# Third stage of an adaLN retention kernel: layer norm of the next chunk written ahead of this chunk's output on VectorE, projections two chunks ahead on TensorE

## The chip, the cores and the metric

One Trainium2 chip, all 8 cores. The batch has 8 sequences, and each core computes one of them with the same program; the cores exchange nothing. The metric is the device time of the slowest core, in microseconds (us).

## What is computed

```python
mod = (silu(c) @ wmod)            # sa, ca, ga, sb, cb, gb: six rows of 1024 for each sequence
ga, gb: sign kept, magnitude at least 0.25
h = layernorm(x) * (1 + ca) + sa
q, k, v = h @ W_q.T, h @ W_k.T, h @ W_v.T           # 16 heads of 64
attn = (q k^T) * gamma_h ** (t - s) / 8  for t >= s
y = groupnorm of (attn @ v), over one head's 64 x 2048 values
x = x + ga * (y @ W_o.T)
h = layernorm(x) * (1 + cb) + sb
s = h @ Win + bin                 # 64 columns
g = sum over 16 of relu(s * W1 + b1) * W2, + b2
x = x + gb * (g @ Wout + bout)
```

x is 8 x 2048 x 1024, float32.

## The kernel before

The work has three stages. The first makes the modulation rows and the transposed bf16 weights. The second goes through the sequence in 16 chunks of 128 positions (retention: a masked part inside the chunk and a running state), and leaves y as bf16 in the SBUF tile `ybf`. A short middle part finishes the group norm's statistics and folds them, ga and cb into the weights `wt_o`, `windup` and a few small tiles. The third stage, the one that the change touches, goes through the 16 chunks again; a chunk is called tau in the code and t here.

All engines have a program written out by hand, in order, with semaphores. Every VectorE operation goes through the helper at L192, so VectorE rows have that line. For a chunk t the third stage does this, and the short names are used from here on:

- **load(t)**: GpSimd's queue, L842, brings the 128 x 1024 block of x into `xa[t%2]`. For t >= 2 it waits until store(t-2) has landed, since that reads the same buffer.
- **A(t)**: TensorE, `p3_A`, L651 and L655, y @ W_o.T for the chunk into `ps01` in two halves of 512 columns. Each half has eight matmuls and one that adds a row. There is one `ps01`: each half waits until x2h(t-1) has read it.
- **x2h(t)**: VectorE, two operations of 512 columns, `x2` = `ps01` + `xa`. They wait for load(t) and A(t). The trace writes `x<-ps,xa`, since buffer numbers are left out.
- **sq(t)**: ScalarE, L757, squares `x2` into `sqs`.
- **statistics**: VectorE, two row sums and three small operations; then the root on ScalarE (L759); then on VectorE the reciprocal and **h(t)**, the normalised chunk in bf16.
- **T(t)**: SyncE's queue, L474, transposes h(t) to `hT[t%2]` by DMA.
- **s(t)**: TensorE, L667, eight matmuls with `windup` into `psS2`.
- **relu(t)**: ScalarE, L769, eight operations.
- **g(t)**: TensorE, L675, eight matmuls; **gb(t)**: ScalarE, L776, a copy of it; **Y(t)**: TensorE, L683 and L685, four matmuls into `psY`.
- **out(t)**: VectorE, `xa` = `psY` + `x2`. It overwrites the buffer that load(t) filled.
- **store(t)**: SyncE's queue, L480, writes `xa` to the output.

The orders in which each engine's program has them: ScalarE sq, root, relu, gb of one chunk, then the next. SyncE T(t), store(t), T(t+1), store(t+1). GpSimd load after load. VectorE x2h(t) to h(t), out(t), x2h(t+1). TensorE A(0), then for each t A(t+1), s(t), g(t), Y(t).

Of the kernel before, what the change touches and what calls it, by code (L numbers as in the profile page):

```python
# [13 lines left out]
NCH = T // C  # L14
# [37 lines left out]
def build_nc():  # L52
# [131 lines left out]
    with nc.Block() as block:  # L184
        @block.vector
        def _(v):
            vn = [0]

            def vop(name, *a, mark=None, **kw):
                if vn[0] > 0:  # L190
                    v.wait_ge(S["vp"], vn[0])
                ins = getattr(v, name)(*a, **kw)  # L192
                vn[0] += 1
                ins.then_inc(S["vp"], 1)
                if mark is not None:
                    vpos[mark] = vn[0]
                return ins
# [54 lines left out]
            for c in range(KB_NCH):  # L252
                p = c % 2
# [130 lines left out]
                    windup_sb[:, 128 * dc:128 * (dc + 1)], cbT_sb[:, dc:dc + 1],  # L384
                    mark=("wfold" if dc == NDC - 1 else None))

            for tau in range(NCH):
                p = tau % 2
                v.wait_ge(S[f"s_xr{p}"], 16 * (tau // 2 + 1))
                v.wait_ge(S["t_A"], 2 * tau + 1)  # L390
                vop("scalar_tensor_tensor", x2[p][:, 0:512], ps01[:, 0:512], 1.0,
                    xa[p][:, 0:512], ALU.mult, ALU.add, mark=("x2h", tau, 0))
                v.wait_ge(S["t_A"], 2 * tau + 2)
                vop("scalar_tensor_tensor", x2[p][:, 512:1024], ps01[:, 512:1024], 1.0,
                    xa[p][:, 512:1024], ALU.mult, ALU.add, mark=("x2h", tau, 1))
                vpos[("x2", tau)] = vpos[("x2h", tau, 1)]
                v.wait_ge(S["sc_sq"], 17 + tau)
                vop("tensor_scalar", sqs[:], sqs[:], 1.0, None, ALU.mult, ALU.add,
                    accum_out=xsq[:, tau:tau + 1])
                vop("tensor_scalar", sqs[:], x2[p][:], 1.0, None, ALU.mult, ALU.add,  # L400
                    accum_out=xsum[:, tau:tau + 1])
                vop("tensor_scalar_mul", mu[:, tau:tau + 1], xsum[:, tau:tau + 1],
                    1.0 / D, mark=("mu", NCH + tau))
                vop("tensor_mul", mu2[:, tau:tau + 1], mu[:, tau:tau + 1],
                    mu[:, tau:tau + 1])
                vop("scalar_tensor_tensor", var[:, tau:tau + 1], xsq[:, tau:tau + 1],
                    1.0 / D, mu2[:, tau:tau + 1], ALU.mult, ALU.subtract,
                    mark=("var", NCH + tau))
                v.wait_ge(S["sc_rho"], 17 + tau)
                vop("reciprocal", rho[:, tau:tau + 1], rho[:, tau:tau + 1])  # L410
                v.wait_ge(S[f"s_hT{p}"], 16 * (8 + tau // 2))
                vop("tensor_scalar", htl[p][:], x2[p][:], mu[:, tau:tau + 1],
                    rho[:, tau:tau + 1], ALU.subtract, ALU.mult, mark=("hA", NCH + tau))
                vpos[("h", NCH + tau)] = vpos[("hA", NCH + tau)]
                v.wait_ge(S["t_o"], tau + 1)
                vop("scalar_tensor_tensor", xa[p][:], psY[:], 1.0, x2[p][:],
                    ALU.mult, ALU.add, mark=("out", tau))

        @block.sync
        def _(s):  # L420
# [64 lines left out]
        def _(t):  # L485
# [21 lines left out]
            for c in range(KB_NCH):  # L507
                p = c % 2
# [137 lines left out]
            def p3_A(tau):  # L646
                for hf in range(2):
                    if tau >= 1:
                        t.wait_ge(S["vp"], vpos[("x2h", tau - 1, hf)])
                    for dj in range(8):  # L650
                        t.matmul(ps01[:, 512 * hf:512 * (hf + 1)],  # L651
                                 ybf[:, 1024 * tau + 128 * dj:1024 * tau + 128 * (dj + 1)],
                                 wt["o"][:, 1024 * dj + 512 * hf:1024 * dj + 512 * (hf + 1)],
                                 start=(dj == 0), stop=False)
                    mm = t.matmul(ps01[:, 512 * hf:512 * (hf + 1)], ones_sb[0:1, :],  # L655
                                  row2_sb[0:1, 512 * hf:512 * (hf + 1)], start=False, stop=True)
                    mm.then_inc(S["t_A"], 1)

            def p3_ffn(tau):
                p = tau % 2  # L660
                t.wait_ge(S[f"s_hT{p}"], 16 * (8 + tau // 2 + 1))
                if tau == 0:
                    t.wait_ge(S["vp"], vpos["wfold"])
                if tau >= 1:
                    t.wait_ge(S["sc_hp"], tau)
                for dc in range(NDC):
                    mm = t.matmul(psS2[:, 0:128], windup_sb[:, 128 * dc:128 * (dc + 1)],  # L667
                                  hT[p][:, 128 * dc:128 * (dc + 1)],
                                  start=(dc == 0), stop=(dc == NDC - 1))
                mm.then_inc(S["t_s"], 1)  # L670
                t.wait_ge(S["sc_hp"], tau + 1)
                if tau >= 1:
                    t.wait_ge(S["sc_g"], tau)
                for j in range(8):
                    mm = t.matmul(psS3[0:64, 0:128], dg_sb[:, 64 * j:64 * (j + 1)],  # L675
                                  qtm[p][:, 128 * j:128 * (j + 1)],
                                  start=(j == 0), stop=(j == 7))
                mm.then_inc(S["t_g"], 1)
                t.wait_ge(S["sc_g"], tau + 1)
                if tau >= 1:  # L680
                    t.wait_ge(S["vp"], vpos[("out", tau - 1)])
                for hf in range(2):
                    t.matmul(psY[:, 512 * hf:512 * (hf + 1)], gb1[p][:],  # L683
                             wout_sb[0:64, 512 * hf:512 * (hf + 1)], start=True, stop=False)
                    mm = t.matmul(psY[:, 512 * hf:512 * (hf + 1)], ones_sb[0:1, :],  # L685
                                  bf_sb[0:1, 512 * hf:512 * (hf + 1)], start=False, stop=True)
                mm.then_inc(S["t_o"], 1)

            p3_A(0)
            for tau in range(NCH):  # L690
                if tau + 1 < NCH:
                    p3_A(tau + 1)
                p3_ffn(tau)

        @block.scalar
        def _(sc):
# [197 lines left out]
```

## Time and profile before

| | |
|---|---|
| time, median of 3 runs | 984.47 us (983.17 to 985.49) |
| time of the profiled execution | 982.82 us |
| its span, slowest core (core 3) | 981.3 us |
| spans of the 8 cores | 969.0 to 981.3 us |
| TensorE matmul busy | 484.2 us, 49% of the span |
| VectorE busy | 377.2 us, 38% |
| ScalarE busy | 215.1 us, 22% |
| mean busy share of the 16 DMA engines, GB/s | 42% (24.0 + 18.2, the two main queues), 75 |

The profile covers the slowest core alone. The span is from its first to its last instruction and the time of the execution has 1.5 us around it. The profile gives a busy time to each engine, the chain of work that ended last, groups of instructions by line, and the waits with the engine that ended them. No engine is busy for more than half of the span. The granted clock is given as a share of full speed. Rows say "idle before" for the time the engine stood still, with what ended it.

### The profile page before, as it was taken

The page shows a single profiled execution, that of the slowest core. Times are in us where ns is not written, and L with a number is a line of the kernel's source. Part 1 is how long each engine was busy: PE and PEld are TensorE (multiplying, and loading weights), DVE is VectorE, ACT ScalarE, POOL GpSimd, SP SyncE. Part 2 cuts the span into 40 slices and gives each one's busy share as a digit, 9 for nine tenths or more (in the row PEclk, how much of TensorE's full clock was granted, in tenths as well). Part 3 has the DMA queues.
Part 4 walks back from the last instruction along what each step waited for, and adds up shares of the span by engine and source line. Part 5 has one row for each costly group of instructions (what it writes and reads, how often), then busy time and mean ns, then how long its engine had stood idle before and what let it go on. Part 6 is the DMA issues. An engine that isn't in the chain of part 4 may idle for free.

```text
span 981.3 us, 8263 instructions; the slowest of 8 cores (969.0 to 981.3 us)
## 1 busy us (share of the span) xinstructions
PE 484.2 (49%) x2526; PEld 209.8 (21%) x2526; DVE 377.2 (38%) x673; ACT 215.1 (22%) x339; POOL 42.8 (4%) x74
## 2 busy tenths in 40 slices
PE   0000131167764865687777676445544545444541
PEld 0000000022332322343333343111111211111210
DVE  0000012335557555656666664433322233322232
ACT  2000001213323131334334412012113112113111
POOL 6000000000000000000000000000000000000000
PEclk9999975578867787877888977575776556765565
DMA  7999999935434253212333221002221112221121
GB/s 104 112 105 96 154 175 135 184 66 96 95 68 75 55 97 64 54 33 58 80 57 72 58 55 22 0 24 64 74 65 54 54 62 73 70 64 53 54 69 38
DMA packets 124415, 73.36 MB, mean 75 GB/s; under 512 B 105312, under 2 KB 117650, under 8 KB 124116
## 3 DMA queue, kind: packets, MB, share of 16 engines
q0 software_dynamic: 20400, 39.26, 24.0%
q1 hardware_dynamic: 103972, 33.58, 18.2%
q8 instruction: 21, 0.34, 0.1%
q14 instruction: 22, 0.18, 0.1%
HBM read 60.62 MB, written 16.78 MB: 79 GB/s over the span
## 4 chain that ended last, share of the span: by engine, by line
DVE 31%; PE 19%; SPq 16%; DMA 13%; issue 9%; ACT 8%; POOL 1%; DVEq 1%; ACTq 0%; POOLq 0%
SPq L428 16%; PE ps L540 9%; DVE sqs L192 8%; DMA kfm<-ktm 5%; DMA hT<-h 5%; ACT qtm L769 5%; DVE st L192 5%; DVE h L192 5%; DMA wsc<-wq 2%; DVE x L192 2%; DVE ktm L192 2%; DVE xa L192 2%; DVE ysumc L192 2%; PE psY L683 2%; PE psY L685 2%
## 5 line engine op out<-in xcount | busy, mean ns | idle before, releaser
L496 PE MATMUL ps<-wmsl,silb_sb 128*1 128x512 bf16 x96 | 37.2, 556 | 159.7 <-DMA wmsl<-wmod 159.7
L651 PE MATMUL ps<-wt_o,ybf 128*128 128x512 bf16 x256 | 89.9, 514 | 32.8 <-DVE x L192 32.8
L192 DVE SCALAR_TENSOR_TENSOR xa<-psY,x 128x1024 f32<-128x1024 f32 x16 | 19.6, 1224 | 187.6 <-PE psY L685 187.6
L540 PE MATMUL ps<-wt_q,hT 128*128 128x512 bf16 x256 | 83.5, 499 | 16.6 <-DMA hT<-h 16.6
L769 ACT ACTIVATE qtm<-psS,b1pp_sb,wp_sb 128x128 bf16<-128x128 f32 x128 | 46.4, 468 | 93.0 <-PE psS L667 93.0
L540 PE MATMUL ps<-wt_k,hT 128*128 128x512 bf16 x256 | 59.5, 387 | 10.4 <-DVE qtm L192 10.4
L192 DVE CAST mrow_sb<-ps 1x512 bf16<-1x512 f32 x12 | 8.1, 679 | 137.4 <-PE ps L496 136.7
L540 PE MATMUL ps<-wt_v,hT 128*128 128x512 bf16 x256 | 59.4, 379 | 0.0
L192 DVE TENSOR_TENSOR st<-psS,mask_sb 128x512 bf16<-128x512 f32 x64 | 44.3, 692 | 36.9 <-PE psS L564 31.4
L718 ACT ACT_TABLE_LOAD x16 | 20.5, 1283 | 156.8 <-DVE var L192 156.8
L704 ACT ACT_TABLE_LOAD x16 | 20.5, 1283 | 155.7 <-DVE ktm L192 155.7
L667 PE MATMUL psS<-hT,windup 128*128 128x128 bf16 x128 | 14.6, 285 | 77.7 <-DMA hT<-h 77.7
L192 DVE TENSOR_SCALAR_CACHE_REDUCE sqs<-sqs 128x1024 bf16<-128x1024 bf16 x32 | 39.0, 1220 | 25.6 <-ACT sqs L757 22.3
L496 PEld LDWEIGHTS ps<-wmsl,silb_sb 128*1 128x1 bf16 x96 | 9.5, 107 | 180.1 <-issue 177.4
L651 PEld LDWEIGHTS ps<-wt_o,ybf 128*128 128x128 bf16 x256 | 28.4, 121 | 86.4 <-issue 77.1
L192 DVE TENSOR_TENSOR qtm<-ps,tabq 128x512 bf16<-128x512 f32 x32 | 22.1, 692 | 63.7 <-PE ps L540 62.2
L564 PE MATMUL psS<-qfm,kfm 64*128 64x128 bf16 x256 | 23.6, 232 | 44.0 <-DMA kfm<-ktm 24.7
L540 PEld LDWEIGHTS ps<-wt_q,hT 128*128 128x128 bf16 x256 | 30.0, 123 | 66.2 <-issue 53.9
L675 PE MATMUL psS<-qtm,dg 128*64 128x128 bf16 x128 | 16.5, 311 | 52.8 <-ACT qtm L769 52.8
L757 ACT ACTIVATE sqs<-x 128x1024 bf16<-128x1024 f32 x16 | 16.9, 1056 | 109.3 <-DVE x L192 109.3
L714 ACT ACTIVATE sqs<-xa 128x1024 bf16<-128x1024 f32 x16 | 16.9, 1055 | 105.0 <-DMA xa<-x 105.0
L540 PEld LDWEIGHTS ps<-wt_k,hT 128*128 128x128 bf16 x256 | 24.9, 99 | 43.5 <-issue 15.9
(133 smaller groups left out, 630.5 us busy)
## 6 DMA issues: line engine op xcount, KB each, us to landing
xa<-x POOLq DMA_DIRECT2D x32, 512.0 KB, 3.6
wmsl<-wmod POOLq DMA_DIRECT2D x12, 1024.0 KB, 12.3
out<-xa SPq DMA_DIRECT2D x16, 512.0 KB, 2.8
wsc<-wq POOLq DMA_DIRECT2D x1, 2048.0 KB, 24.3
wsc<-wk POOLq DMA_DIRECT2D x1, 2048.0 KB, 42.8
wsc<-wv POOLq DMA_DIRECT2D x1, 2048.0 KB, 62.9
wsc<-wo POOLq DMA_DIRECT2D x1, 2048.0 KB, 81.6
mask_sb<-c_mask POOLq DMA_DIRECT2D x1, 512.0 KB, 3.8
```

Of the source, the lines that this page charges most:

```text
L192: ins = getattr(v, name)(*a, **kw)
L428: s.dma_start_transpose(dst, wsc[i][128 * oc:128 * (oc + 1), :]).then_inc(S[f"s_wt{nm}"], 16)
L496: mm2 = t.matmul(ps4[0:1, :], silb_sb[:, dc:dc + 1], wmsl[:, 512 * dc:512 * (dc + 1)], start=(dc == 0), stop=(dc == NDC - 1))
L540: mm = t.matmul(ps01[:, 512 * hf:512 * (hf + 1)], hT[p][:, 128 * dc:128 * (dc + 1)], wt[nm][:, 1024 * dc + 512 * hf:1024 * dc + 512 * (hf ...
L564: mm = t.matmul(psS[:, 128 * r:128 * (r + 1)], kfm[p][64 * gg:64 * (gg + 1), 128 * jj:128 * (jj + 1)], qfm[p][64 * gg:64 * (gg + 1), 128 * ...
L651: t.matmul(ps01[:, 512 * hf:512 * (hf + 1)], ybf[:, 1024 * tau + 128 * dj:1024 * tau + 128 * (dj + 1)], wt["o"][:, 1024 * dj + 512 * hf:10 ...
L683: t.matmul(psY[:, 512 * hf:512 * (hf + 1)], gb1[p][:], wout_sb[0:64, 512 * hf:512 * (hf + 1)], start=True, stop=False)
L685: mm = t.matmul(psY[:, 512 * hf:512 * (hf + 1)], ones_sb[0:1, :], bf_sb[0:1, 512 * hf:512 * (hf + 1)], start=False, stop=True)
L704: sc.activation(tabq[p][:], lng_sb[:], AF.Exp, bias=0.0, scale=tvec_sb[:, c:c + 1])
L714: sc.square(sqs[:], xa[p][:]).then_inc(S["sc_sq"], 1)
L718: sc.activation(rho[:, c:c + 1], var[:, c:c + 1], AF.Sqrt, bias=actb_sb[:, 1:2], scale=1.0).then_inc(S["sc_rho"], 1)
L769: act = sc.activation(qtm[p][:, 128 * j:128 * (j + 1)], psS2[:, 0:128], AF.Relu, bias=b1pp_sb[:, j:j + 1], scale=wp1_sb[:, j:j + 1])
```

## The change

The layer-norm part of the third stage's VectorE loop (x2h to h) becomes a function `v3_pre(tau)`. It is called for chunks 0 and 1 ahead of the loop, and for chunk t+2 behind out(t) inside it. VectorE's order becomes pre(0), pre(1), out(0), pre(2), out(1), pre(3), and so on: h(t+1) now stands ahead of out(t). On TensorE, `p3_ffn` is cut in two: `p3_s` (s) and `p3_go` (g and Y). A(0) and A(1) come first; in the loop A(t+2) stands between s(t) and g(t). The operations, their sizes, the waits written at each, the buffers, and the programs of ScalarE, SyncE and GpSimd stay as they are.

```diff
-            for tau in range(NCH):
+            def v3_pre(tau):
                 p = tau % 2
                 v.wait_ge(S[f"s_xr{p}"], 16 * (tau // 2 + 1))
                 v.wait_ge(S["t_A"], 2 * tau + 1)
...
                 vpos[("h", NCH + tau)] = vpos[("hA", NCH + tau)]
+
+            v3_pre(0)
+            v3_pre(1)
+            for tau in range(NCH):
+                p = tau % 2
                 v.wait_ge(S["t_o"], tau + 1)
                 vop("scalar_tensor_tensor", xa[p][:], psY[:], 1.0, x2[p][:],
                     ALU.mult, ALU.add, mark=("out", tau))
+                if tau + 2 < NCH:
+                    v3_pre(tau + 2)
...
-            def p3_ffn(tau):
+            def p3_s(tau):
                 p = tau % 2
                 t.wait_ge(S[f"s_hT{p}"], 16 * (8 + tau // 2 + 1))
...
                 mm.then_inc(S["t_s"], 1)
+
+            def p3_go(tau):
+                p = tau % 2
                 t.wait_ge(S["sc_hp"], tau + 1)
                 if tau >= 1:
                     t.wait_ge(S["sc_g"], tau)
...
             p3_A(0)
+            p3_A(1)
             for tau in range(NCH):
-                if tau + 1 < NCH:
-                    p3_A(tau + 1)
-                p3_ffn(tau)
+                p3_s(tau)
+                if tau + 2 < NCH:
+                    p3_A(tau + 2)
+                p3_go(tau)
```

VectorE in the middle of the third stage, before: from h of an even chunk on (buffer numbers shown: `h0`, `x2_0` and `xa0` belong to even chunks, `x2_1` and `xa1` to odd ones).

```order
L192 TENSOR_SCALAR h0<-x2_0,mu,rho 128x1024 [waits s_hT0,vp]
L192 SCALAR_TENSOR_TENSOR xa0<-psY,x2_0 128x1024 [waits t_o,vp]
L192 SCALAR_TENSOR_TENSOR x2_1<-ps01,xa1 128x512 [waits s_xr1,t_A,vp]
L192 SCALAR_TENSOR_TENSOR x2_1<-ps01,xa1 128x512 [waits t_A,vp]
L192 TENSOR_SCALAR sqs,xsq<-sqs 128x1024 [waits sc_sq,vp]
L192 TENSOR_SCALAR sqs,xsum<-x2_1 128x1024 [waits vp]
```

The same engine and place with the change.

```order
L192 TENSOR_SCALAR h0<-x2_0,mu,rho 128x1024 [waits s_hT0,vp]
L192 SCALAR_TENSOR_TENSOR xa1<-psY,x2_1 128x1024 [waits t_o,vp]
L192 SCALAR_TENSOR_TENSOR x2_1<-ps01,xa1 128x512 [waits s_xr1,t_A,vp]
L192 SCALAR_TENSOR_TENSOR x2_1<-ps01,xa1 128x512 [waits t_A,vp]
L192 TENSOR_SCALAR sqs,xsq<-sqs 128x1024 [waits sc_sq,vp]
L192 TENSOR_SCALAR sqs,xsum<-x2_1 128x1024 [waits vp]
```

Behind h of an even chunk now stands out of the odd chunk before it, and the x2h behind that reads the `xa1` which this out has just written, refilled by a load in between.

TensorE in the middle of the third stage, before: s, g and Y of a chunk, then A (the last matmul of its second half is left out).

```order
L667 MATMUL psS<-hT,windup 128x128 [waits s_hT1,sc_hp]
L667 MATMUL psS<-hT,windup 128x128 x7
L675 MATMUL psS<-qtm,dg 64x128 [waits sc_hp,sc_g]
L675 MATMUL psS<-qtm,dg 64x128 x7
L683 MATMUL psY<-wout_sb,gb_1 128x512 [waits sc_g,vp]
L685 MATMUL psY<-bf_sb,ones_sb 128x512
L683 MATMUL psY<-wout_sb,gb_1 128x512
L685 MATMUL psY<-bf_sb,ones_sb 128x512
L651 MATMUL ps<-wt_o,ybf 128x512 [waits vp]
L651 MATMUL ps<-wt_o,ybf 128x512 x7
L655 MATMUL ps<-row_sb,ones_sb 128x512
L651 MATMUL ps<-wt_o,ybf 128x512 [waits vp]
```

The same engine and place with the change (line numbers are the changed kernel's: L674 is s, L658 and L662 are A, L685 is g, L693 and L695 are Y).

```order
L674 MATMUL psS<-hT,windup 128x128 [waits s_hT1,sc_hp]
L674 MATMUL psS<-hT,windup 128x128 x7
L658 MATMUL ps<-wt_o,ybf 128x512 [waits vp]
L658 MATMUL ps<-wt_o,ybf 128x512 x7
L662 MATMUL ps<-row_sb,ones_sb 128x512
L658 MATMUL ps<-wt_o,ybf 128x512 [waits vp]
L658 MATMUL ps<-wt_o,ybf 128x512 x7
L662 MATMUL ps<-row_sb,ones_sb 128x512
L685 MATMUL psS<-qtm,dg 64x128 [waits sc_hp,sc_g]
L685 MATMUL psS<-qtm,dg 64x128 x7
L693 MATMUL psY<-wout_sb,gb_1 128x512 [waits sc_g,vp]
L695 MATMUL psY<-bf_sb,ones_sb 128x512
```

A, with its two waits for VectorE, moved from behind Y to between s and g.

## Rows read from the trace of the kernel before

**Rows 1.** Chain of work that ended last, whole span, shares by line.

```profile
SPq L428 16%; PE ps L540 9%; DVE sqs L192 8%; DMA kfm<-ktm 5%; DMA hT<-h 5%; ACT qtm L769 5%; DVE st L192 5%; DVE h L192 5%; DMA wsc<-wq 2%; DVE x L192 2%; DVE ktm L192 2%; DVE xa L192 2%; DVE ysumc L192 2%; PE psY L683 2%; PE psY L685 2%
```

**Rows 2.** Stretch of third stage: busy PE, PEld, DVE, ACT, POOL, granted clock, DMA share, GB/s.

```profile
660.00:800.00 140.00, 70.48 (x254) 26.18 (x254) 45.10 (x84) 28.68 (x69) 3.70 (x7) 0.63 0.21 66
```

**Rows 3.** Waits from 640 us on: waiter, waited for, us in total, times, longest.

```profile
POOL xa L842 <- DMA out<-xa: 336.7, 13, 91.4
...
PE ps L651 <- DVE x L192: 32.8, 14, 2.3
```

**Rows 4.** Timeline of one chunk: start, duration, engine, line, operation, idle before.

```profile
764.82 1.22 DVE L192 SCALAR_TENSOR_TENSOR xa<-psY,x 128x1024 f32<-128x1024 f32 x1 [11.90 <-PE psY L685]
766.14 1.49 DVE L192 SCALAR_TENSOR_TENSOR x<-ps,xa 128x512 f32<-128x512 f32 x2
766.17 0.34 SPq L480 DMA_DIRECT2D out<-xa  x1
766.98 3.57 PE L651 MATMUL ps<-wt_o,ybf 128*128 128x512 bf16 x8 [2.34 <-DVE x L192]
...
767.78 1.06 ACT L757 ACTIVATE sqs<-x 128x1024 bf16<-128x1024 f32 x1 [5.58 <-DVE x L192]
...
769.56 0.53 POOL L842 DMA_DIRECT2D xa<-x  x1 [20.30 <-DMA out<-xa]
...
770.49 0.60 PE L655 MATMUL ps<-row_sb,ones_sb 1*128 1x512 bf16 x1
...
771.02 2.60 PE L651 MATMUL ps<-wt_o,ybf 128*128 128x512 bf16 x8
...
773.22 0.81 DVE L192 TENSOR_SCALAR h<-x,mu,rho 128x1024 bf16<-128x1024 f32 x1
...
773.56 0.39 PE L655 MATMUL ps<-row_sb,ones_sb 1*128 1x512 bf16 x1
774.17 1.23 SPq L474 DMA_TRANSPOSE hT<-h  x1
...
777.45 1.01 PE L667 MATMUL psS<-hT,windup 128*128 128x128 bf16 x8 [3.50 <-DMA hT<-h]
778.61 2.90 ACT L769 ACTIVATE qtm<-psS,b1pp_sb,wp_sb 128x128 bf16<-128x128 f32 x8 [5.83 <-PE psS L667]
...
781.76 1.03 PE L675 MATMUL psS<-qtm,dg 128*64 128x128 bf16 x8 [3.30 <-ACT qtm L769]
782.94 0.26 ACT L776 CAST gb<-psS 64x128 bf16<-64x128 f32 x1 [1.43 <-PE psS L675]
...
785.81 1.22 DVE L192 SCALAR_TENSOR_TENSOR xa<-psY,x 128x1024 f32<-128x1024 f32 x1 [11.78 <-PE psY L685]
```

**Rows 5.** The line of the 16 third-stage loads, L842: issue to landing.

```profile
DMA to landing us min/median/max: 3.4/3.6/4.2
```

**Rows 6.** The line of the 16 stores, L480: issue to landing.

```profile
DMA to landing us min/median/max: 2.6/2.8/3.1
```

**Rows 7.** Timeline near the third stage's start: half an A, and T(0).

```profile
642.74 1.90 PE L651 MATMUL ps<-wt_o,ybf 128*128 128x512 bf16 x8
...
648.06 1.22 SPq L474 DMA_TRANSPOSE hT<-h  x1
```

**Rows 8.** Timeline of the last chunk: T(15) and out(15).

```profile
963.04 1.23 SPq L474 DMA_TRANSPOSE hT<-h  x1
...
974.82 1.22 DVE L192 SCALAR_TENSOR_TENSOR xa<-psY,x 128x1024 f32<-128x1024 f32 x1 [11.91 <-PE psY L685]
```

**Rows 9.** Timeline of the second stage: two transposes that follow each other on SyncE's queue.

```profile
515.07 1.22 SPq L462 DMA_TRANSPOSE kfm<-ktm  x1
...
516.43 1.25 SPq L450 DMA_TRANSPOSE hT<-h  x1
```

**Rows 10.** Timeline of the middle part: a train of matmuls, its last single weight load.

```profile
620.10 6.37 PE L633 MATMUL ps<-wt_o,bbf 128*1 128x512 bf16 x16 [2.06 <-DVE bbf L192]
...
625.60 0.36 PEld L633 LDWEIGHTS ps<-wt_o,bbf 128*1 128x1 bf16 x2 [0.30 <-issue]
```

## The prediction

> **What bounds the kernel now.** I read the chain of work that ended last first [rows 1]. No line has more than 16% of it, and the pieces are from all three stages, so the stage that the change touches has to be read by itself. In its stretch no engine is busy for more than about half of the 140 us [rows 2]: it is bound by latency. The timeline of one chunk then shows why [rows 4]. One chunk is a single chain: out(5) at 764.82, x2h(6), sq(6) on ScalarE, the statistics and h(6) on VectorE until 774.03, the transposing DMA T(6) at 774.17, s(6) at 777.45, relu, g, gb, Y, and out(6) at 785.81. Each step waits for the one before. Only A(7) and load(7) run beside it: A fills TensorE from 766.98 to about 773.9, ahead of s at 777.45, and load(7) is issued at 769.56 and used at about 787. So both cost nothing today. T(0) starts at 648.06 and T(15) at 963.04 [rows 7, 8]: 314.98 us for 15 chunks, 21.00 us each. The waits name the two resources that become important: the load stands behind the store that reads its buffer, and A behind the x2h that frees `ps01` [rows 3].
>
> **What the change moves.** VectorE gets x2h, statistics and h of chunk t+1 ahead of out(t). Chunk t+1 is thus to start while chunk t is still on ScalarE and TensorE. How much of it can overlap? sq(t+1) stands behind gb(t) on ScalarE, in order, and the statistics of t+1 need sq(t+1). So only x2h(t+1) gets off the chain, together with Y(t) and the wait for it. That part is real: from the end of gb(6) at 783.20 today's chain goes through Y, out and x2h until the next sq, which starts 5.5 us behind gb (5.58 idle in front of sq). After the change sq(t+1) follows gb(t) at once.
>
> Three things pay for it. **First**, out(t) now stands behind h(t+1) on VectorE: 0.10 and 1.22 us. SyncE's queue still has store(t) ahead of T(t+1), so T waits for out and for the store's issue: 0.13 to the store, 0.34 for it, 0.14 between two entries of that queue (516.43 less the end of the one at 515.07) [rows 4, 9]. T starts 0.61 us behind out's end. **Second**, A(t+2) stands between s(t) and g(t). In today's place it is hidden; there, it is on the path: it lasts 6.8 us from its first matmul to the point where the next could start (773.56 less 766.98 is 6.58, and some 0.25 for the last), while relu hides only 4.31 us between the starts of s and g. **Third**, and the largest, x2h(t+1) follows directly on out(t-1). It reads `xa[(t+1)%2]`, which is the buffer that out(t-1) has just written: store(t-1) has to land, load(t+1) has to be issued and land, and only then VectorE goes on. A(t+2) waits for x2h(t+1), since there is one `ps01`, and g(t) is queued behind A(t+2) on TensorE. In the kernel before, a whole out(t) chain of 21 us covered this round trip; now nothing does.
>
> **The loop that sets the new period.** From the end of one out to the end of the next, all from rows 4 unless said:
> - out's end (766.04) to the store's issue: 0.13
> - store's issue to load's issue (769.56): 3.39, which has the landing of the store (2.6 to 3.1) in it [rows 6]
> - load's issue to landing: 3.6 by the median of 16, 3.4 to 4.2 [rows 5]; and some 0.15 until VectorE starts (TensorE starts 3.28 behind T's issue): 3.75
> - x2h's start to A's first matmul (766.14 to 766.98): 0.84
> - A: 6.8
> - g's start to gb's end (781.76 to 783.20): 1.44 at the clock of that row. In the new order g comes straight behind A's second half, which rows show at the higher level, so I take 0.4 off (eight matmuls at half the time): 1.05
> - gb's end to sq's start: 0, both on ScalarE and nothing else wanted
> - sq's start to h's end (767.78 to 774.03): 6.25
> - h's end to out's end: 0.10 + 1.22 = 1.32; Y has long been done by then
>
> Sum: 0.13 + 3.39 + 3.75 + 0.84 + 6.8 + 1.05 + 6.25 + 1.32 = 23.53 us, against 21.00 before. The mean of TensorE's clock in this stage, 0.63 [rows 2], is a mix of two levels: eight matmuls took 3.57 us at the lower one (1.2 GHz) and 1.90 at the higher (2.4 GHz) [rows 4, 7]. A train that begins after idleness runs at the lower level first. In the chunk shown its first half and part of its second are slow; in the middle part a train that starts at 620.10 was still slow at 625.60 [rows 10]. By that row a colder A is about 7.2 us, which is my upper bound; 6.3 is the lower. With the load at 3.4 or 4.2, g at 1.05 or 1.44, and the store's landing up to 0.7 later since a transpose now follows it in the same queue, the period is between 22.8 and 25.6.
>
> The load's time can be compared with the Trainium skill, page "DMA: Bandwidth & Descriptors", section "Anatomy of one DMA — SWDGE (gpsimd) path": a fixed 2.0 us and the bytes over 436 GB/s. For 512 KB that makes an estimate of 3.2 us where the row has 3.6; by it the loop would be 0.4 us shorter and the time some 5 us lower. Its section "Rules for kernel authors" wants a DMA issued early and its semaphore waited for late; the change does the second of these in reverse.
>
> **The whole stage.** *Start:* T(0) stays at 648.06 [rows 7]. s(0) at +3.28, its matmuls 0.9, A(2) 6.8, g and gb 1.05, sq(1) to h(1) 6.25, out(0) 1.32: out(0) ends at 667.66. (x2h(1) has its load since long, and A(1) is done: no wait.) *Steady:* the loop holds for each step in which an A follows, A(3) to A(15): 13 steps of 23.53 = 305.9, so out(13) ends at 973.55. *End:* without an A, the chain goes by SyncE's queue: T(14) at +0.61, from T to gb's end 9.03 (774.17 to 783.20), sq to h 6.25, out 1.32, T(15) +0.61, and from T(15) to out(15)'s end 13.00 (963.04 to 976.04 [rows 8]): 30.82. x2h(15) is ready at about +8.8, ahead of sq(15) at +9.64. So out(15) ends at 1004.4, against 976.0: **+28.3 us**. What is behind it (the last store) and all ahead of T(0) stay. On the profiled execution's 982.82 us that is 1011.1; the median of the runs is 1.65 higher, so **1012 us**.
>
> In the two places at the end T is issued 0.47 us behind a store. The Trainium skill says on the same page, section "Queues, rings and completion order", that each DMA engine takes a queue's entries in order. By its 436 GB/s the store's data take an estimated 1.2 us, so T would be 0.7 late each time, and the sum would be 1.5 us higher. No row here has a transpose behind a store.
>
> **Rivals.**
> *The load does not gate (faster).* If x were in place by the time A is wanted, the loop would close over SyncE's queue: out's end to T 0.61, to s 3.28, s 0.9, A 6.8, 1.05, 6.25, 1.32 = 20.21 us, 3.3 less than my loop. The time would be 1012 - 13 x 3.32 = 969, faster than before by 1.6%. For it: the pipeline would then do what its order suggests. Against it: the round trip from out to x2h must fall from 7.27 to under 3.95 us, and the store's landing with the load's issue alone is 3.39. The wait stands in the code. Chance 4%.
> *TensorE at the higher clock (about the same).* If A ran at 2.4 GHz throughout, it would last 4.3 (twice 1.83 and 0.3), the period would be 21.03, and the time 979, at most 0.6% under before. For it: s, A, g and Y stand closer together. Against it: with my loop TensorE stands idle some 9 us between Y and s and 3 us between s and A, while A starts slow today after 2.34 us. Chance 4%.
> *The store and load slow each other or the transpose (slower still).* Today no store, load and transpose share a stretch; after it, all three fall within 8 us of each out. The transpose's 3.1 us or so could delay the store's or the load's landing by up to 2 us beyond what I took: period 25.5 and more, 1038. For it: the new nearness. Against it: the DMA share of the stage is 0.21 [rows 2]. Chance 6%.
> That the change might not do what it says can be left out: the programs are written by hand, and the listings show both orders.
>
> **How the numbers follow.** The forecast has 86% and its bounds: a period of 22.8 gives 1012 - 9.5 = 1002; one of 24.9, where two of the upper ends meet, gives 1012 + 18 = 1030. The range 1000 to 1032 leaves out the four and four on the low side and most of the six above. Two medians of this kernel can be told apart at about 0.2%, 2 us. Faster by more: the first rival and most of the second, 0.06. Same: 0.02. Slower: 0.92.
>
> **What would show it.** Right: on VectorE a wait of some 7.3 us in front of `x<-ps,xa`, ended by the DMA `xa<-x`, 13 or 14 times; GpSimd's load 3.4 us behind each store; A starting 0.8 us behind x2h and g right behind A, with TensorE's wait for relu gone; sq right behind gb; out directly behind h; a period near 23.5 us; T 0.5 us behind the store's issue. Wrong: x2h that starts at once behind out (first rival, or a load that I misplace), A of 4.3 us, a period under 22.5, or a T that lands more than 4 us after its issue.

## The result and the profile after

The changed kernel takes 1017.41 us (median of 10 runs, 1016.03 to 1021.5) against 984.67 us for the kernel before in the same series. The ratio is 1.0332, with a 95% interval of 1.0312 to 1.0352: slower, by 32.7 us. 1012 had been forecast. In some executions the cores of one die show a lower granted clock and take longer; one execution of one version below was such, and its time and ratio leave it out.

| | before | after |
|---|---|---|
| median, us | 984.67 | 1017.41 |
| span of the slowest core, us | 981.3 | 1015.8 |
| T(0) issued at | 648.06 | 650.09 |
| out(0), out(13), out(15) start at | 659.52, 932.80, 974.82 | 667.72, 977.51, 1009.39 |
| period of out, mean of out(0) to out(13) | 21.02 | 23.83 |
| T(0)'s start to out(15)'s end | 327.98 | 360.52 |

Of the 34.5 us between the two spans 2.0 lie ahead of T(0), in work that the change doesn't touch (the slowest core was core 3 before and is core 6 now), and 32.5 in the third stage. The chain of work that ended last now holds A (L658) with 9% of the span and the transfers `xa<-x` and `out<-xa` with 5 and 4%; none of the three stands in [rows 1] (L547 is the L540 of before):

```profile
SPq L435 16%; PE ps L658 9%; PE ps L547 9%; DVE sqs L192 7%; DMA kfm<-ktm 5%; DMA xa<-x 5%; DVE h L192 4%; DVE st L192 4%; DMA out<-xa 4%; DMA wsc<-wq 2%; DVE ktm L192 2%; DVE xa L192 2%; DVE ysumc L192 2%; DMA hT<-h 2%; ACT sqs L769 2%
```

`DMA hT<-h` fell from 5% to 2%: the transposes of the third stage have left the chain. In the third stage the busy times per 140 us are lower than in [rows 2], at nearly the same granted clock (busy PE, PEld, DVE, ACT, POOL, clock, DMA share, GB/s):

```profile
660.00:800.00 140.00, 55.18 (x218) 21.19 (x219) 39.06 (x72) 26.48 (x66) 3.17 (x6) 0.64 0.20 57
```

The waits from 640 us on (waiter, waited for, us in total, times, longest) show the new one, VectorE's x2h on the load. It was in no row before:

```profile
POOL xa L854 <- DMA out<-xa: 375.8, 13, 97.1
...
DVE x L192 <- DMA xa<-x: 105.7, 14, 8.5
ACT gb L788 <- PE psS L685: 103.5, 16, 7.7
...
PE ps L658 <- DVE x L192: 38.4, 13, 3.8
```

One turn of the loop in the timeline of the changed kernel, from out(12) to out(13) (L487 is store, L854 load, L481 T, L674 s, L781 relu, L658 and L662 A, L685 g, L788 gb, L769 sq). It answers to [rows 4]:

```profile
953.74 1.23 DVE L192 SCALAR_TENSOR_TENSOR xa<-psY,x 128x1024 f32<-128x1024 f32 x1
955.10 0.34 SPq L487 DMA_DIRECT2D out<-xa  x1
955.59 1.39 SPq L481 DMA_TRANSPOSE hT<-h  x1
958.49 0.53 POOL L854 DMA_DIRECT2D xa<-x  x1 [23.23 <-DMA out<-xa]
959.50 1.01 PE L674 MATMUL psS<-hT,windup 128*128 128x128 bf16 x8 [10.44 <-DMA hT<-h]
...
960.66 2.90 ACT L781 ACTIVATE qtm<-psS,b1pp_sb,wp_sb 128x128 bf16<-128x128 f32 x8 [8.28 <-PE psS L674]
...
962.27 1.49 DVE L192 SCALAR_TENSOR_TENSOR x<-ps,xa 128x512 f32<-128x512 f32 x2 [7.30 <-DMA xa<-x]
963.10 3.57 PE L658 MATMUL ps<-wt_o,ybf 128*128 128x512 bf16 x8 [2.59 <-DVE x L192]
966.61 0.60 PE L662 MATMUL ps<-row_sb,ones_sb 1*128 1x512 bf16 x1
967.14 2.82 PE L658 MATMUL ps<-wt_o,ybf 128*128 128x512 bf16 x8
969.89 0.38 PE L662 MATMUL ps<-row_sb,ones_sb 1*128 1x512 bf16 x1
970.21 0.63 PE L685 MATMUL psS<-qtm,dg 128*64 128x128 bf16 x8
970.99 0.26 ACT L788 CAST gb<-psS 64x128 bf16<-64x128 f32 x1 [7.42 <-PE psS L685]
971.15 1.05 ACT L769 ACTIVATE sqs<-x 128x1024 bf16<-128x1024 f32 x1
...
976.59 0.81 DVE L192 TENSOR_SCALAR h<-x,mu,rho 128x1024 bf16<-128x1024 f32 x1
977.51 1.23 DVE L192 SCALAR_TENSOR_TENSOR xa<-psY,x 128x1024 f32<-128x1024 f32 x1
```

Read it backwards. out(13) follows h(14) at once, and h(14) follows sq(14) by the same 6.25 us as before. sq(14) starts as gb(13) ends. g(13) starts when A(15) lets TensorE go, though relu(13) was done at 963.6. A(15) waits for x2h(14), and x2h(14) for the load, whose buffer the store of out(12) had to leave first. s(13), at 959.50, stands in nobody's way.

### The profile page after: what moved, and what is told of

It reads as the page before. It is cut to its first block, busy times and chain, and to the rows that moved or that the text cites. A ratio compares the mean times of both kernels' runs of the same rounds, so it can differ in the third digit from the quotient of the medians.

```text
span 1015.8 us, 8237 instructions; the slowest of 8 cores (1010.2 to 1015.8 us)
## 1 busy us (share of the span) xinstructions
PE 465.3 (46%) x2500; PEld 206.8 (20%) x2526; DVE 377.1 (37%) x673; ACT 213.7 (21%) x339; POOL 42.6 (4%) x74
## 4 chain that ended last, share of the span: by engine, by line
DVE 28%; PE 23%; DMA 18%; SPq 16%; issue 9%; ACT 3%; POOL 1%; DVEq 1%; ACTq 0%; POOLq 0%
SPq L435 16%; PE ps L658 9%; PE ps L547 9%; DVE sqs L192 7%; DMA kfm<-ktm 5%; DMA xa<-x 5%; DVE h L192 4%; DVE st L192 4%; DMA out<-xa 4%; DMA wsc<-wq 2%; DVE ktm L192 2%; DVE xa L192 2%; DVE ysumc L192 2%; DMA hT<-h 2%; ACT sqs L769 2%
## 5 line engine op out<-in xcount | busy, mean ns | idle before, releaser
L658 PE MATMUL ps<-wt_o,ybf 128*128 128x512 bf16 x246 | 93.2, 541 | 39.5 <-DVE x L192 38.4
L674 PE MATMUL psS<-hT,windup 128*128 128x128 bf16 x128 | 16.2, 306 | 162.6 <-DMA hT<-h 162.6
L547 PE MATMUL ps<-wt_q,hT 128*128 128x512 bf16 x240 | 77.7, 494 | 23.4 <-DMA hT<-h 18.7
L781 ACT ACTIVATE qtm<-psS,b1pp_sb,wp_sb 128x128 bf16<-128x128 f32 x128 | 46.4, 468 | 130.1 <-PE psS L674 130.1
L547 PE MATMUL ps<-wt_k,hT 128*128 128x512 bf16 x256 | 59.5, 387 | 10.3 <-DVE qtm L192 10.3
L192 DVE SCALAR_TENSOR_TENSOR x<-ps,xa 128x512 f32<-128x512 f32 x32 | 22.1, 692 | 109.7 <-DMA xa<-x 105.7
L547 PE MATMUL ps<-wt_v,hT 128*128 128x512 bf16 x256 | 59.4, 379 | 0.0
L730 ACT ACT_TABLE_LOAD x16 | 20.5, 1283 | 158.3 <-DVE var L192 158.3
L716 ACT ACT_TABLE_LOAD x16 | 20.5, 1283 | 156.6 <-DVE ktm L192 156.6
L658 PEld LDWEIGHTS ps<-wt_o,ybf 128*128 128x128 bf16 x256 | 29.8, 126 | 91.8 <-issue 86.0
L674 PEld LDWEIGHTS psS<-hT,windup 128*128 128x128 bf16 x128 | 12.4, 137 | 167.1 <-issue 167.1
L547 PEld LDWEIGHTS ps<-wt_q,hT 128*128 128x128 bf16 x256 | 30.0, 123 | 68.2 <-issue 55.9
L547 PEld LDWEIGHTS ps<-wt_k,hT 128*128 128x128 bf16 x256 | 25.1, 99 | 43.1 <-issue 15.2
L547 PEld LDWEIGHTS ps<-wt_v,hT 128*128 128x128 bf16 x256 | 24.0, 97 | 32.8 <-issue 5.8
## 6 DMA issues: line engine op xcount, KB each, us to landing
wsc<-wk POOLq DMA_DIRECT2D x1, 2048.0 KB, 43.3
```

The costliest lines, as they stand in the source:

```text
L547: mm = t.matmul(ps01[:, 512 * hf:512 * (hf + 1)], hT[p][:, 128 * dc:128 * (dc + 1)], wt[nm][:, 1024 * dc + 512 * hf:1024 * dc + 512 * (hf ...
L658: t.matmul(ps01[:, 512 * hf:512 * (hf + 1)], ybf[:, 1024 * tau + 128 * dj:1024 * tau + 128 * (dj + 1)], wt["o"][:, 1024 * dj + 512 * hf:10 ...
L716: sc.activation(tabq[p][:], lng_sb[:], AF.Exp, bias=0.0, scale=tvec_sb[:, c:c + 1])
L730: sc.activation(rho[:, c:c + 1], var[:, c:c + 1], AF.Sqrt, bias=actb_sb[:, 1:2], scale=1.0).then_inc(S["sc_rho"], 1)
L781: act = sc.activation(qtm[p][:, 128 * j:128 * (j + 1)], psS2[:, 0:128], AF.Relu, bias=b1pp_sb[:, j:j + 1], scale=wp1_sb[:, j:j + 1])
```

## Experiments

All runs are compared with the kernel before on the same chip; "period" is the mean distance from one out to the next, out(0) to out(13), on the slowest core. The edits start from the changed kernel. The kernel before took 987.0 or 986.6 us in the series of the experiments and 984.67 in that of the changed kernel, so the ratios compare two versions better than the times where the difference is a few us.

| edit | time, us | ratio to before (95%) | period, us |
|---|---|---|---|
| none (the changed kernel) | 1017.41 | 1.033 (1.031 to 1.035) | 23.83 |
| out in tiles of its own | 974.82 | 0.989 (0.986 to 0.992) | 20.50 |
| A behind Y | 936.00 | 0.950 (0.946 to 0.954) | 17.56 |
| both | 936.86 | 0.950 (0.948 to 0.953) | 17.78 |
| T(t+1) ahead of store(t) | 1015.79 | 1.030 (1.027 to 1.032) | 23.86 |
| half a load | 1014.57 | 1.029 (1.026 to 1.031) | 23.58 |
| A behind Y, T ahead of store | 920.71 | 0.933 (0.932 to 0.935) | 16.81 |
| these two and out's tiles | 896.05 | 0.908 (0.906 to 0.911) | 14.93 |
| T ahead, out's tiles, A between s and g, ScalarE's order changed | 840.14 | 0.852 (0.850 to 0.854) | 11.28 |

### Out in tiles of its own

`lng_sb` and `mask_sb` are free by the third stage and have the size.

```diff
+    ot = [lng_sb, mask_sb.bitcast(F32)]
...
-                vop("scalar_tensor_tensor", xa[p][:], psY[:], 1.0, x2[p][:],
+                if tau >= 2:
+                    v.wait_ge(S["s_out"], 16 * (tau - 1))
+                vop("scalar_tensor_tensor", ot[p][:], psY[:], 1.0, x2[p][:],
...
-                s.dma_start(out_d[128 * tau:128 * (tau + 1), :], xa[p][:]).then_inc(
+                s.dma_start(out_d[128 * tau:128 * (tau + 1), :], ot[p][:]).then_inc(
...
-                        g.wait_ge(S["s_out"], 16 * (tau - 1))
+                        g.wait_ge(S["vp"], vpos[("x2h", tau - 2, 1)])
```

> The changed kernel, except that out(t) writes to two tiles of its own (two tiles that the third stage no longer needs), so load(t+1) waits for x2h(t-1) and not for store(t-1). A(t+2) stays between s(t) and g(t). Theory 1 (the round trip store, load, x2h closes the loop through A): the wait of 7.4 us of x2h for the load goes; the loop closes over SyncE's queue, out's end to T 0.64, to s 3.85, s 0.8, A 6.3 (it follows s at once, as in the first chunk of the changed kernel, 654.18 to 660.48), g to gb 1.04, sq to h 6.25, out 1.34: 20.1 us in place of 23.8, so 1017 - 13 x 3.7 = 969 us. Rival (A between s and g costs it alone, and the wait for the load is idle time that something else would fill): no change within 0.3%, 1014 to 1020.

974.82 us, 1.1% under the kernel before and 42.6 less than the changed kernel; 13 times the 3.33 us that the period fell by is 43.3. The timeline of this run shows what the loop is now (L490 store, L484 T, L857 load, L677 s, L661 and L665 A, L688 g):

```profile
874.39 1.23 DVE L193 SCALAR_TENSOR_TENSOR lng_sb<-psY,x 128x1024 f32<-128x1024 f32 x1
875.72 1.49 DVE L193 SCALAR_TENSOR_TENSOR x<-ps,xa 128x512 f32<-128x512 f32 x2
875.75 0.34 SPq L490 DMA_DIRECT2D out<-lng_sb  x1
876.24 1.41 SPq L484 DMA_TRANSPOSE hT<-h  x1
877.76 0.53 POOL L857 DMA_DIRECT2D xa<-x  x1 [19.75 <-DVE x L193]
880.35 1.01 PE L677 MATMUL psS<-hT,windup 128*128 128x128 bf16 x8 [10.64 <-DMA hT<-h]
881.15 3.62 PE L661 MATMUL ps<-wt_o,ybf 128*128 128x512 bf16 x8
```

x2h has no wait, and A follows s, 5.5 us behind out's end (875.62 to 881.15) in place of 8.1 in the changed kernel. So the wait for the load was in the loop, and the rival falls. The expectation was 5.8 us too low. The period came out at 20.50 for 20.1 (its terms as listed add up to 20.2). On this core T needs 4.1 us to s in place of 3.85. That is not the load which now runs beside T: the cores with even numbers take 3.9 with a load beside it and without one, and those with odd numbers 4.0 (4.1 on this one); the period is 20.47 to 20.50 on all eight.

### A behind g and Y

```diff
                 p3_s(tau)
+                p3_go(tau)
                 if tau + 2 < NCH:
                     p3_A(tau + 2)
-                p3_go(tau)
```

> The changed kernel, except that TensorE's order is s(t), g(t), Y(t), A(t+2): the VectorE half of the change alone. The wait of x2h for the load stays. Theory 1: x2h(t+1) no longer stands in front of g(t), the loop closes over ScalarE and SyncE's queue: 0.64 + 3.85 + 5.75 (s to gb's end without A, 4.31 + 1.44) - 0.1 + 6.25 + 1.34 = 17.7 us; the load is back 8.8 us behind out, sq(t+1) wants it at 10.2. 1017 - 13 x 6.1 - 3 at the start = 935 us, faster than the kernel before by 5%. Rival (the round trip of the buffer alone costs it, wherever A stands): 1014 to 1020. Rival 2 (nearness of store, load and transpose): still above 985.

936.00 us: the VectorE half of the change, alone, makes the kernel 5% faster than the one before. The rivals are out. The waits of this run show why this is the better test of what the load's wait means:

```profile
POOL xa L854 <- DMA out<-xa: 299.0, 13, 95.3
...
DVE x L192 <- DMA xa<-x: 105.5, 14, 8.4
...
PE psS L685 <- ACT qtm L781: 52.7, 16, 3.3
```

x2h waits for the load as long as in the changed kernel, 105.5 us for 105.7, and it costs nothing: g no longer stands behind the A that x2h releases. g waits for relu again, as in the kernel before.

### Both

> Both edits: out(t) writes to tiles of its own, and A(t+2) stands behind Y(t). Theory 1: the round trip is no part of the loop any more once A is out of the way, so nothing is gained over A's place alone: 17.7 us, 935 us, within 0.5% of the run with TensorE's order alone. Rival (each of the two costs is its own and they add): clearly below that run, by the gain of the separate tiles alone (some 48 us if theory 1 is right on those).

936.86 us, no difference from A's place alone. The slowest core, whose period is given, was core 6 in one and core 5 in the other. Core by core the periods agree: 17.5 to 17.6 on the even cores in both runs, 17.7 to 17.8 on the odd ones, where T takes 4.0 us to s in place of 3.9. So the four kernels make a table that does not add:

| period, us | out in load's buffer | out in its own |
|---|---|---|
| A between s and g | 23.83 | 20.50 |
| A behind Y | 17.56 | 17.78 |

The buffer costs 3.33 where A holds up g, and nothing where it doesn't. A's place costs 6.27 with the shared buffer and 2.72 without. The 2.72 is for the most part what A lasts beyond relu: from s to g it is 7.15 us on average with A between them and 4.12 with A behind Y. Of those 3.0 us g and gb give 0.4 back, since g runs faster right behind A (0.63 us in place of 1.03).

### SyncE's order alone

```diff
-            for tau in range(NCH):
+            def p3_T(tau):
                 p = tau % 2
                 s.wait_ge(S["vp"], vpos[("h", NCH + tau)])
...
                 ).then_inc(S[f"s_hT{p}"], 16)
+
+            p3_T(0)
+            for tau in range(NCH):
+                p = tau % 2
+                if tau + 1 < NCH:
+                    p3_T(tau + 1)
                 s.wait_ge(S["vp"], vpos[("out", tau)])
```

> The changed kernel with one edit: on SyncE's queue T(t+1) stands ahead of store(t). Theory 1: in the changed kernel s(t+1) is far ahead of A, which waits for x2h and so for the load, so T's place is off the loop: the period stays at 23.8. Only the end, where no A follows, gets shorter: T(15) starts 2.4 us earlier (1.34 + 0.64 + 0.57 - 0.13) and T(14) too, of which x2h(15) takes 1.0 back: 1017.4 - 4 = 1013.5 us. Rival (out and store ahead of T are part of each step's cost): 13 x 2.4 = 31 us less, 986.

1015.79 us with the period at 23.86 as against 23.83. T issued 0.03 us behind out's start in place of 0.49 behind the store's issue, and no turn is shorter for it: the mean of the eight cores' periods is 23.8 us in both. From out(13) to out(15) it is 28.7 us in place of 31.9. The medians differ by 1.6 us; by the two ratios, 1.0295 and 1.0332, it is 3.6, about the 3.2 of the trace and the 4 expected. The two intervals overlap; the period decides it.

### Half a load

```diff
-                    g.dma_start(xa[tau % 2][:], x_d[128 * tau:128 * (tau + 1), :]).then_inc(
+                    g.dma_start(xa[tau % 2][0:64, :], x_d[128 * tau:128 * tau + 64, :]).then_inc(
```

> The changed kernel, except that each third-stage load brings partitions 0 to 63 alone (256 KB in place of 512; the other half of x2 is computed from what the buffer held, so the lower half of each chunk's output is not the reference's). Theory 1: load's landing is a term of the loop, so each of 13 steps gets shorter by what the landing does. 128 KB landed in 2.8 us and 512 KB in 3.6, so 256 KB in some 3.1: 0.5 us x 13 = 7 us less, 1010.5. Rival (the wait for the load only fills time that another chain takes as well, as in the runs with TensorE's order mended): 1017.4, no change.

On the slowest core the period fell by 0.25 us, half of what I expected, and the row of this line has a landing of 3.4 us where the changed kernel's slowest core has 3.6 (issue to landing of L854):

```profile
DMA to landing us min/median/max: 3.1/3.4/3.6
```

But the two rows are of different cores, core 5 and core 6, and the other cores have more to say. Their median landings are 3.5 to 4.2 us for the whole load in the changed kernel, and 3.3 to 3.5 for half of it. The mean of the eight periods fell from 23.79 to 23.31 us, and every core's is shorter, by 0.26 to 0.77. From out's end to x2h it was 7.85 us on average over cores and turns and is 7.36; from x2h to gb it is 8.2 in both. So the round trip lost 0.49 us and the period 0.48, the size that theory 1 gave, and the rival falls. The time of the slowest core fell by less: 2.8 us, or 4.3 by the two ratios (1.0288 and 1.0332, whose intervals just touch). This run supports theory 1 and does not carry it: in the run with SyncE's order alone the round trip is shorter too, 7.62 us on average over the cores, and there x2h to gb takes 8.4 and the period stays.

### A behind Y, and T ahead of the store

> A(t+2) behind Y(t), and on SyncE's queue T(t+1) ahead of store(t), the order in which VectorE makes h(t+1) and out(t). Theory 1: T no longer waits for out and store (1.34 + 0.64) and has no store in front of it (0.57): by that chain 15.3 us. But store(t) now waits for T's issue, and x2h(t+2) comes 8.7 us behind h(t+1), so sq(t+2) starts at 10.3, 1.1 later than gb: the buffer closes the loop again, at 16.5 us. 935 - 14 x 1.2 = 918 us. Rival (the transpose behind a store costs nothing, SyncE's order has slack): 935, no change against the run with TensorE's order alone.

920.71 us, 15.3 less than A's place alone (period 16.81 for 16.5 expected). Here SyncE's order is worth something, since T is in the loop. The timeline (L481 T, L493 store, L860 load, L794 gb, L775 sq) shows the buffer coming back as the limit, as expected:

```profile
750.50 1.23 DVE L192 SCALAR_TENSOR_TENSOR xa<-psY,x 128x1024 f32<-128x1024 f32 x1
750.53 1.24 SPq L481 DMA_TRANSPOSE hT<-h  x1
751.93 0.47 SPq L493 DMA_DIRECT2D out<-xa  x1
...
755.32 0.53 POOL L860 DMA_DIRECT2D xa<-x  x1 [16.52 <-DMA out<-xa]
...
758.93 0.26 ACT L794 CAST gb<-psS 64x128 bf16<-64x128 f32 x1 [1.43 <-PE psS L691]
759.25 1.49 DVE L192 SCALAR_TENSOR_TENSOR x<-ps,xa 128x512 f32<-128x512 f32 x2 [7.52 <-DMA xa<-x]
...
760.88 1.06 ACT L775 ACTIVATE sqs<-x 128x1024 bf16<-128x1024 f32 x1 [1.69 <-DVE x L192]
```

sq now waits 1.69 us for x2h, which waits for the load.

> All three: A(t+2) behind Y(t), T(t+1) ahead of store(t), out in tiles of its own. Theory 1: with T early, the buffer closes the loop at 16.8 us in the run without tiles of its own; with them the chain T, s, relu, g, gb, sq, h remains: 0.13 + 3.28 + 5.75 - 0.1 + 6.25 = 15.3, some 0.1 to 0.2 more for a load beside T. 920.7 - 14 x 1.4 = 901 us. Rival (the separate tiles bring nothing, as in the run with A behind Y and SyncE's order as it was): 920.

With out's own tiles as well, 896.05 us and a period of 14.93 (15.4 expected): the same tiles that bring nothing where T is late bring 25 us where T is early.

### ScalarE's order

TensorE's order here is that of the changed kernel again (s(0), then A(t+2), g(t), Y(t), s(t+1)), and ScalarE has a new one:

```diff
+            a3_sq(0)
+            a3_rho(0)
+            for tau in range(NCH):
+                if tau + 1 < NCH:
+                    a3_sq(tau + 1)
+                a3_relu(tau)
+                if tau + 1 < NCH:
+                    a3_rho(tau + 1)
+                a3_gb(tau)
```

> T(t+1) ahead of store(t), out in tiles of its own, and ScalarE's order changed: sq(t+1), relu(t), root(t+1), gb(t). TensorE: A(t+2), g(t), Y(t), s(t+1). Now the statistics of chunk t+1 run beside relu(t), which they could not before. The loop then goes out(t-1), x2h(t+1) 0.84, A(t+2) 6.5, g and gb 1.04 to 1.44, Y 0.3 + 1.4 to 2.1, out 1.3: 11.4 to 12.5 us; by relu's side 1.5 + 1.1 + 2.9 + 0.3 + 1.2 + 2.4 + 1.3 = 10.7. T and s of t+1 are done 11.3 us behind out, just in time. 13 steps of 11.8 in place of 16.8 of the best run so far: 920.7 - 65 - 5 = 850 to 862 us. Rival (sq in front of relu holds up relu, since sq waits for x2h; what the statistics gain, relu loses): no better than 900.

840.14 us, 14.8% under the kernel before and the best of all versions here. Against the run of 896.05 us two things changed, ScalarE's order and A's place, and no run parts them. It beat the expectation by 10 us, with a period of 11.28 for 11.8. TensorE's granted clock rose to 0.81, in the stretch where the changed kernel has 0.64 and the one with A behind Y 0.68:

```profile
660.00:800.00 140.00, 107.62 (x480) 43.17 (x478) 79.12 (x146) 53.97 (x136) 6.34 (x12) 0.81 0.36 113
```

A lasts 5.2 to 6.7 us in it, 5.9 on average of 13 turns (5.92 in the one from 702.34), where I had taken 6.5. In that turn relu is done at 706.99 and g starts at 708.26, when A ends: A keeps g waiting for 1.3 us. In the changed kernel's turn above it was 6.7 (963.56 to 970.21). So a long A ahead of g need not cost much. It did in the changed kernel, where g's input had been made long before and A's release came late.

## Why the prediction was right, point by point

**The mechanism** held in each of its parts: x2h's wait for the load (7.27 us by the sum, 7.30 in the row at 962.27), A behind x2h, g behind A, sq right behind gb, out right behind h, T 0.49 us behind the store's issue. The two edits that break the loop at different places took 43 and 81 us off, and half a load took off the period what it took off the round trip. The edit at T's place, which is off the loop, left its period as it was.

**The sum**, by the turn shown above: 0.13, 3.39 and 3.75 were 0.13, 3.39 and 3.78; x2h to A 0.83 for 0.84; A 7.11 for 6.8; g and gb 1.04 for 1.05; gb to sq -0.10 for 0; sq to h 6.25 for 6.25; h to out's end 1.34 for 1.32. That turn is 23.77 us, and in it A makes the difference: eight matmuls of its second half took 2.82 us, where the row of before had 2.60 [rows 4]. The mean of the 13 turns on this core is 23.83, 0.30 above my 23.53, and it divides otherwise. From out's end to x2h it is 7.55 us for 7.27, with a median of 7.43, and 8.51 and 7.97 in two turns in which the store landed late. From x2h to g it is 7.73 for 7.64, so A lasts 6.9 for 6.8; from g to sq 0.94 for 1.05; the rest is 7.61 for 7.57. So the round trip was the term that I had most too short. On the other seven cores it is longer still, 7.64 to 8.14 us, and from x2h to gb's start it is shorter by nearly as much (7.8 to 8.4 us, 8.5 on this core), so that the eight periods lie between 23.60 and 23.88. Why A is shorter on the cores with the longer round trip, no run here shows.

**The total**: forecast +28.3 us from T(0) to the end, measured +32.5. (The sum made 1012.8, which the text rounds down to 1012.) The loop's 0.30 makes 3.9 of the 4.2 missing. The end adds 1.05, where T twice needs 3.9 us to s behind a store and I had 3.28; the start takes 0.74 back, since A(2) comes straight behind s(0) and took 6.3 us. The 2.0 us ahead of T(0) are in the two traces, of different cores, but not in the sum.

**The rivals.** That the load wouldn't gate was priced with a period of 20.21. The separate tiles made that case, with 20.50, and the time came to 974.8 for 969. That TensorE would run at the higher clock did not come about in this kernel (0.64 in the stage, 0.63 before). That store, load and transpose slow one another did, but by less than I had allowed. The median landings of the eight cores were 2.6 to 2.8 us before and are 2.9 to 3.1 for the store; 3.5 to 4.0 before and 3.5 to 4.2 now for the load; 3.1 before and 3.6 to 3.8 now for the transpose, which is off the loop. The rule from the Trainium skill (page "DMA: Bandwidth & Descriptors", section "Queues, rings and completion order"), that each DMA engine takes a queue's entries in order, had given me an estimate of 0.7 us more for a transpose behind a store. The trace agrees: from T to s it is 3.89 to 4.04 us on average in the changed kernel and 3.32 to 3.35 before, 0.6 to 0.7 more. By the fixed part and the rate that the Trainium skill gives on the same page, section "Anatomy of one DMA — SWDGE (gpsimd) path", the load was an estimated 3.2 us. The rows have 3.5 to 4.2. For half the bytes that rate gives an estimate of 0.6 us less; the medians of the cores fell by 0.1 to 0.9. The rows decide.

**What was missed.** The text asked what the change costs, and had the better version in its hands: it says that A waits for x2h and that g is queued behind A. It did not ask what the VectorE half would do without the TensorE half. By the rows of the kernel before alone that is 0.61 + 3.28 + 5.75 (s to gb's end) + 6.25 + 1.32 = 17.2 us. The expectation worked out later from the changed kernel's rows had 17.7, and 17.56 and 936 us were measured. The two halves were judged as one.

## What to carry to other kernels

When a step is moved ahead, look for the buffer that it reads and who wrote to it last: a reload that had a whole iteration of cover may have none, and then its round trip (here store's issue, landing, load's issue, landing: 7.3 us) counts in full. Whether such a wait costs anything is decided by what is queued behind it, on its own engine and on the engine that it releases. The same 105 us of waiting cost 43 us with A ahead of g and nothing with A behind Y. Give each half of a two-part change its own sum, and close the loop of the period over every in-order queue that it passes, then take the longest.

## What the runs showed of the hardware

- A transpose issued 0.49 us behind a 512 KB store on the same queue landed in 3.6 to 3.8 us (medians of the cores) where one by itself took 3.1, and its issue held the queue for 1.41 us in place of 1.22. With the transpose ahead of the store it was 3.1 again.
- Behind a store it made a difference which core it was, in every run with that order: store 2.9 us, T to s 3.9 on cores 0, 2, 4, 6 (4.0 on core 4 in the changed kernel), and store 3.1, T to s 4.0 (4.1 once) on cores 1, 3, 5, 7. By itself T needed 3.3 on all. A load beside the transpose changed neither. Two runs whose slowest cores differ should be compared core by core.
- Halving a load from 512 to 256 KB took the median landing from 3.5 to 4.2 us to 3.3 to 3.5, over the eight cores.
- TensorE's mean granted clock from 660 to 800 us was 0.63 of full speed at 21.0 us per chunk, 0.64 at 23.8, 0.67 at 20.5, 0.68 at 17.6, 0.70 at 16.8, 0.72 at 14.9 and 0.81 at 11.3, with the same matmuls per chunk. So it was higher in the versions with a short period, though not in strict order. In the fastest, A lasts 5.9 us on average, and 6.9 in the changed kernel.
